# Second layer norm's routing in a bank of its own and an iteration later, and early row maxima ahead of the products

### Which function is being tuned?

```python
# x: [8, 256, 128] f32; 16 heads of 8; 8 experts, F = 352, top 2
x = x + 0.5 * ffn(layernorm(x))
x = x + attn(layernorm(x))
x = x + 0.5 * ffn(layernorm(x))

def attn(x):
    q, k, v = split(x @ qkv_w.T)
    q, k = q * cos + rotate_half(q) * sin, k * cos + rotate_half(k) * sin
    s = einsum('bhqd,bhkd->bhqk', q, k) * SCALE
    s = s + where(j > i, 0.0, j - i) * slopes * 8.0
    return (softmax(s) @ v) @ proj_w.T + proj_b

def ffn(x):
    scores = softmax(x @ router_w)
    w, idx = top_k(scores, 2)
    h = gelu(x @ w1[e]) * (x @ v1[e]);  y = h @ w2[e]      # for every expert e
    return w[0] * y[idx[0]] + w[1] * y[idx[1]] + bias
```

### Which lines change?

The transposes, logits and ranks of the second layer norm go, for batches 0 to 5, to bank 2, which `scores_2` gives up: it now turns over two banks instead of three. The transposes move from slot 13 to slot 15, the copy and the logits from slots 14 and 15 to slots 0 and 1 of the next iteration, the top 2 to slot 2, ranks to slot 4, positions to slot 5. Batch 6's stand in the first four blocks of `blocks(1)`, and batch 7's work there moves four blocks later. GpSimd's scatters of a batch come after the next layer norm's statistics, but for the last iteration. In the blocks ahead of attention, VectorE takes the early row maxima before the product of up projections instead of after it.

```diff
@@ -182,6 +182,8 @@
         ysb = cut(2952, YS * P).rearrange("p (s d) -> p s d", s=YS)
         rc = cut(0, 2 * N).rearrange("p (s n) -> p s n", s=2)
         rsn = cut(512, 2 * N).rearrange("p (s n) -> p s n", s=2)
+
+        xT_r = cut(512, N)
         oT = cut(1024, 512)
         xT = cut(1536, N)
         att = cut(1792, N).rearrange("p (t d) -> p t d", t=TB)
@@ -262,12 +264,16 @@
 
         bank = [ctx.enter_context(nc.psum_tensor(f"bank{i}", [P, 512], F32)) for i in range(8)]
 
-        lg2, rank2 = bank[4][:, N:N + 16], bank[4][:, N + 32:N + 56].rearrange("p (t e) -> p t e", e=E)
+
+        def routing_of(b):
+            bk = bank[2] if b < SPLIT else bank[4]
+            return bk[:, 0:N], bk[:, N:N + 16], bk[:, N + 32:N + 56].rearrange("p (t e) -> p t e", e=E)
+
 
 
         up_a, up_v = [bank[0:1], [bank[0], bank[2]]], [bank[1:2], [bank[1], bank[5]]]
         psH, psX = [bank[2:4], [bank[6], bank[3]]], [bank[4], bank[7]]
-        psS1, psS2, psO, psD, psA = bank[5:7], bank[0:3], bank[3], bank[4], bank[7]
+        psS1, psS2, psO, psD, psA = bank[5:7], bank[0:2], bank[3], bank[4], bank[7]
         psY = bank[2:4]
 
         def routing_bank(c):
@@ -680,16 +686,17 @@
             for b in range(B):
                 if b + 2 < B:
                     project_bias(b + 2)
-                if b >= 2:
-                    scatter2(b - 2)
-                if b == B - 1:
-                    zero_scatter(1)
                 if b + 2 < B:
                     for step in range(3):
                         split_qk(b + 2, step)
+                if b == B - 1:
+                    scatter2(b - 2)
+                    zero_scatter(1)
                 if b >= 1:
                     number_pairs(b - 1)
                     rstd_of(2, b - 1, 2 * b - 2, TB)
+                if 2 <= b < B - 1:
+                    scatter2(b - 2)
                 if b + 3 < B:
                     rstd_of(1, b + 3, 2 * b + 6, TB)
                 if b == B - 2:
@@ -706,21 +713,23 @@
                                    allow_small_or_imprecise_dtypes=True).then_inc(numbered, 1)
                 if b >= 1:
                     copy_again(b - 1)
-            scatter2(B - 2)
             for n in range(FIRST[1], sum(NB)):
                 y_scatter(n)
                 i = n - FIRST[1]
                 if i == 0:
                     number_pairs(B - 1)
+                if 4 <= i < 6:
+                    scatter2(B - 2, [NT - 4 + i - 4])
+                if i == 5:
                     rstd_of(2, B - 1, 2 * B - 2, TB)
-                if i == 3:
+                if i == 7:
                     copy_again(B - 1)
-                if 8 <= i < 10:
-                    scatter2(B - 1, [NT - 2 + i - 8])
-                if i == 10:
+                if 12 <= i < 14:
+                    scatter2(B - 1, [NT - 2 + i - 12])
+                if i == 14:
                     zero_scatter(2)
-                if 12 <= i < 16:
-                    add_ffn_bias(1, i - 12)
+                if 16 <= i < 20:
+                    add_ffn_bias(1, i - 16)
 
 
         @block.scalar
@@ -792,12 +801,14 @@
 
             def last_attention(i):
 
-                if i == 1:
+                if i == 0:
+                    xT_copy(2, B - 2, xT_l, routing_of(B - 2)[0])
+                if i == 5:
                     aT_copy(B - 1)
-                if i == 4:
+                if i == 8:
                     ln2(B - 1)
-                if i == 5:
-                    xT_copy(2, B - 1, xT_l, psD[:, 0:N])
+                if i == 9:
+                    xT_copy(2, B - 1, xT_l, routing_of(B - 1)[0])
 
             def ln2(b):
                 if b >= 2:
@@ -873,7 +884,7 @@
                 if j % 4 == 0 and g >= RING:
                     act.wait_ge(pv_full, g - RING + 1)
                 nc.scalar.activation(probs[:, g % RING, kt, 2 * (hp % 2):2 * (hp % 2) + 2, :],
-                                     psS2[(b * 16 + j) % 3][:, :].rearrange("p (h n) -> p h n", h=2), exp).then_inc(exp_done, 1)
+                                     psS2[j % 2][:, :].rearrange("p (h n) -> p h n", h=2), exp).then_inc(exp_done, 1)
 
             def oT_copy(b, half):
                 act.wait_ge(pv_full, 4 * b + 2 * half + 2)
@@ -929,6 +940,8 @@
             for b in range(B):
                 for s in range(16):
                     attention_exp(b, s)
+                    if s == 0 and b >= 2:
+                        xT_copy(2, b - 2, xT_r, routing_of(b - 2)[0])
                     if s == shift(b) and b + 2 < B:
                         xT_copy(1, b + 2, xT, psA[:, 0:N])
                     if s == 1 + shift(b) and b + 2 < B:
@@ -952,8 +965,6 @@
                         ln2(b - 1)
                     if s == max_slot(b) and b + 1 < B:
                         max_row(b + 1, 1)
-                    if s == 14 and b >= 1:
-                        xT_copy(2, b - 1, xT, psD[:, 0:N])
                     if s == 15 and b + 3 < B:
                         ln_at(b + 3)
             oT_copy(B - 1, 1)
@@ -1141,6 +1152,9 @@
                 for n in range(first, last + 1):
                     if n > first:
                         hT_copy(r, n - 1)
+                        if r == 0:
+                            for i in s1_early(n - 1):
+                                row_max(0, i)
                     if n < last:
                         dve.wait_ge(gelu_done, n + 1)
                         dve.wait_ge(v_full, n + 1)
@@ -1160,26 +1174,33 @@
 
             def last_attention(i):
 
-                if i == 0:
-                    normalize(B - 1, 1)
+                lg2, rank2 = routing_of(B - 1)[1:]
                 if i == 1:
+                    route_max(1, B - 2, lg2)
+                    route_index(1, B - 2, lg2)
                     gates(1, 1, 0, slice(0, SPLIT * TB))
                 if i == 2:
+                    route_top(1, B - 2)
+                if i == 3:
+                    route_pos(1, B - 2, rank2)
+                if i == 4:
+                    normalize(B - 1, 1)
+                if i == 6:
                     attention_add(B - 1)
                     dve.wait_ge(x2_done, B)
                     ln_stats(2, 2 * B - 2, TB)
-                if i == 6:
+                if i == 10:
                     route_max(1, B - 1, lg2)
                     route_index(1, B - 1, lg2)
-                if i == 7:
+                if i == 11:
                     route_top(1, B - 1)
                     gates(1, 0, 4, slice(SPLIT * TB, NT))
-                if i == 8:
+                if i == 12:
                     route_pos(1, B - 1, rank2)
-                if i == 9:
+                if i == 13:
                     zero_rows(2)
-                if 10 <= i < 13:
-                    block_table(2, i - 10)
+                if 14 <= i < 17:
+                    block_table(2, i - 14)
 
             def between_blocks(n):
                 if n == 0:
@@ -1205,9 +1226,6 @@
                         rotate_sin(b)
                 for j in near_parts(n):
                     near_low(j // H, j % H)
-                if n:
-                    for i in s1_early(n - 1):
-                        row_max(0, i)
                 if n == 30:
                     max_low(0)
 
@@ -1343,12 +1361,16 @@
             for b in range(B):
                 for s in range(16):
                     if s == 2 and b >= 2:
-                        route_pos(1, b - 2, rank2)
-                    if s == 3 and b == B - 1:
+                        route_max(1, b - 2, routing_of(b - 2)[1])
+                        route_index(1, b - 2, routing_of(b - 2)[1])
+                        route_top(1, b - 2)
+                    if s == 5 and b >= 2:
+                        route_pos(1, b - 2, routing_of(b - 2)[2])
+                    if s == 6 and b == B - 1:
                         zero_rows(1)
-                    if 5 <= s < 8 and b == B - 1:
-                        block_table(1, s - 5)
-                    if s == 8 and b == B - 1:
+                    if 7 <= s < 10 and b == B - 1:
+                        block_table(1, s - 7)
+                    if s == 11 and b == B - 1:
                         gates(1, 0, 0, slice(0, SPLIT * TB))
                     if s == 9 and b >= 1:
                         attention_add(b - 1)
@@ -1376,11 +1398,6 @@
                         normalize(b, 0)
                     if s == 13 and b + 3 < B:
                         combined_stats(b + 3)
-                    if s == 15 and b >= 1:
-                        route_max(1, b - 1, lg2)
-                        route_index(1, b - 1, lg2)
-                        route_top(1, b - 1)
-            route_pos(1, B - 2, rank2)
             blocks(1)
             gates(1, 1, 4, slice(SPLIT * TB, NT))
             for b in range(SPLIT, B):
@@ -1517,18 +1534,26 @@
             def last_attention(i):
 
                 if i == 0:
+                    pe.wait_ge(rt[1], rt_at(1, B - 2, 0))
+                    pe.wait_ge(att_done, 4 * B - 2)
```

(44 more changed lines are left out.)

### What did one profiled run look like?

How to read it: one execution, slowest core, us unless ns; L and a number is a source line. 1 busy time by engine, 2 the same in 40 slices (tenths; PEclk the granted TensorE clock), 3 DMA queues, 4 the chain that set the end, 5 groups by cost and what they waited for, 6 DMA issues and landing times.

```text
span 497.1 us, 10906 instructions
## 1 busy us (share of the span) xinstructions
PE 436.4 (88%) x3447; PEld 365.2 (73%) x3447; DVE 318.2 (64%) x935; ACT 249.2 (50%) x585; POOL 237.1 (48%) x321
## 2 busy tenths in 40 slices
PE   1999988989888885998989898989788999999990
PEld 1878878878888763676867676767557988888880
DVE  3767879768656565285868686857436675554672
ACT  4745644454434544445565646464664554554441
POOL 7267796555442314044535353614244568643341
PEclk9999999989999999799999999999998999999996
DMA  8991121223220101121212111110022123223522
GB/s 232 294 123 54 51 76 46 71 67 89 73 72 22 51 22 44 43 65 34 54 53 55 52 52 37 49 35 23 14 86 64 54 63 113 60 60 91 160 75 79
DMA packets 50633, 35.51 MB, mean 71 GB/s; under 512 B 5754, under 2 KB 47706, under 8 KB 50538
## 3 DMA queue, kind: packets, MB, share of 16 engines
q1 hardware_dynamic: 45140, 23.90, 19.8%
q0 software_dynamic: 4784, 10.54, 6.2%
q10 hardware_dynamic: 656, 0.40, 0.3%
HBM read 15.37 MB, written 13.01 MB: 57 GB/s over the span
## 4 chain that ended last, share of the span: by engine, by line
PE 57%; DVE 8%; issue 7%; ACT 5%; POOL 4%; DMA 3%; ACTq 1%; SPq 1%; POOLq 0%; DVEq 0%
PE bank L1582 6%; PE bank L1485 6%; PE bank L1606 5%; PE bank L1478 5%; PE bank L1621 5%; PE bank L1467 4%; PE bank L1468 3%; PE bank L1469 3%; PE bank L1585 3%; PE bank L1586 3%; PE bank L1609 2%; PE bank L1610 2%; POOL yp L538 2%; PE bank L1457 2%; DVE nm L1260 2%
## 5 line engine op out<-in xcount | busy, mean ns | idle before, releaser
L538 POOL DMA_INDIRECT yp<-scr,dest x77 | 76.6, 995 | 91.4 <-ACT scr L768 63.4
L1260 DVE TENSOR_REDUCE nm<-bank 128x2 f32<-128x512 f32 x128 | 83.7, 684 | 42.4 <-PE bank L1586 40.9
L875 ACT ACTIVATE stage<-bank 128x512 f32<-128x512 f32 x128 | 75.2, 596 | 67.2 <-PE bank L1610 66.1
L1485 PE MATMUL bank<-wd,scr 128*128 (+1 forms) x462 | 64.5, 276 | 1.3 <-ACT scr L761 1.3
L1467 PE MATMUL bank<-wu,xbT 128*128 x154 | 62.7, 407 | 2.1 <-DVE xbT L1126 1.8
L1134 DVE COPY scr<-bank 128x256 f32<-128x256 f32 x77 | 32.5, 422 | 47.9 <-PE bank L1478 46.7
L1485 PEld LDWEIGHTS bank<-wd,scr 128*128 128x128 f32 (+1 forms) x462 | 60.2, 191 | 1.8 <-issue 1.7
L1582 PE MATMUL bank<-qk_rows 126*128 126x256 bf16 x256 | 50.3, 278 | 5.5 <-DVE nm L1260 5.2
L781 ACT ACTIVATE scr<-bank 128x352 f32<-128x352 f32 x77 | 35.7, 464 | 33.3 <-PE bank L1469 32.9
L1606 PE MATMUL bank<-qk_rows 128*128 128x256 bf16 x256 | 50.0, 277 | 2.4 <-DMA qk_rows<-wd 1.9
L1469 PE MATMUL bank<-wu,xbT 128*128 x154 | 50.6, 329 | 0.0
(11 more groups left out here) (218 smaller groups left out, 954.5 us busy)
## 6 DMA issues: line engine op xcount, KB each, us to landing
qk_rows<-lev SPq DMA_DIRECT2D x96, 64.0 KB
scr<-xs SPq DMA_DIRECT2D x77, 64.5 KB
stage<-yp SPq DMA_DIRECT2D x8, 256.0 KB, 4.0
scr<-yp SPq DMA_DIRECT2D x6, 256.0 KB, 3.2
stage<-in_w SPq DMA_DIRECT2D x8, 176.0 KB, 4.4
stage<-in_v SPq DMA_DIRECT2D x8, 176.0 KB, 5.1
xs<-qk_rows SPq DMA_DIRECT2D x3, 451.5 KB, 11.6
yp<-scr,dest POOLq DMA_INDIRECT x77
```

What stands on the lines that cost most here:

```text
L538: nc.gpsimd.indirect_dma_start(out=yp[PHASE[n]][:, :], out_offset=bass.IndirectOffsetOnAxis(ap=dest[:, n:n + 1], axis=0), in_=ysb[:, n % Y ...
L875: nc.scalar.activation(probs[:, g % RING, kt, 2 * (hp % 2):2 * (hp % 2) + 2, :], psS2[(b * 16 + j) % 3][:, :].rearrange("p (h n) -> p h n" ...
L1260: nc.vector.tensor_reduce(nm[:, qt, 2 * hp:2 * hp + 2], psS1[i % 2][:, :].rearrange("p (h n) -> p h n", h=2), AX.X, ALU.max, negate=True). ...
L1485: i = nc.tensor.matmul(ph[n % len(ph)][:, 3 * P:4 * P], hTs[0:w, n % 2, k * P:(k + 1) * P], wd[0:w, bass.ds(experts[n], 1), k, :].rearrang ...
```

### How fast was the old version?

| what | before |
|---|---|
| time, median of 3 | 500.82 us |
| profiled execution, its own time | 498.95 us |
| its span | 497.1 us |
| granted TensorE clock, mean | 0.978 |
| TensorE busy (matmuls) | 436.4 us (88%) |
| VectorE busy | 318.2 us (64%) |
| ScalarE busy | 249.2 us (50%) |
| GpSimd busy | 237.1 us (48%) |
| TensorE busy in 281 to 306 us (one attention iteration) | 23.52 of 25.00 us |
| TensorE busy in 354.1 to 372 us (the last one) | 14.99 of 17.90 us |
| TensorE busy in 377 to 482 us (blocks after attention) | 103.33 of 105.00 us |

### Faster or slower?

The kernel now needs 1.3% more time.

The changed kernel took 507.46 us (median of 10 runs, 504.21 to 513.62), against 500.48 us for the kernel before in the same jobs: a ratio of 1.013 (95% interval 1.0092 to 1.0167). It is slower by 7.0 us in the medians and by 6.5 us at that ratio. Two of the ten times, 512.3 and 513.62 us, and one of four in the last experiment, 503.1 us, fell in a slower state of the chip with a lower clock, and the ratios leave such runs out while the medians in us do not. The profiled execution took 508.57 us, with a span of 506.7 us and a mean granted clock of 0.972.

The account below looks back on a forecast made before the run. The prediction took TensorE to lead where the change acts. From 500.8 us it took 3.0 ahead of attention and 0.5 in attention, and added 1.0 behind: 498.3 us, 8 times in 10 between 494.5 and 502.5.

Parts of the forecast that it names:

- The sum for attention: Attention: removed waits of 4.9 and 3.8 us, nearly all given back by two score banks; 0.5 us gained over six iterations.
- Early maxima: Expert blocks ahead of attention: maxima taken before the products free the bank sooner; 3.0 us gained of about 3.8 us waits.
- Two banks instead of three: Attention scores: score 15 waits for exponential 13, not 12, giving back nearly all of the 8.7 us of removed waits.
- The way to the other side: Attention and scatters: two banks cost 0.7 us net per iteration, later scatters 3 us, giving 503 us; slower by over 0.3%: 0.19.
- the turn to these blocks: Turn to the last blocks: scatters 3 to 4 us later, against about 2.5 us of TensorE's tail; 1.0 us lost.

Follow-up runs that it names:

- the last experiment: The changed kernel with positions of batches 0 to 4 in slot 12, scatters at the iteration's end, batch 7's statistics ahead of batch 6's scatters: 495.9 us, ratio 0.9898.

### Why was the prediction wrong?

The forecast was 498.3 us, 2.5 us under the 500.8 us that it started from, with 8 chances in 10 between 494.5 and 502.5. The change was slower: 507.46 against 500.48 us in the same jobs, a ratio of 1.013.

**The main cause.** The change gained 4.9 us ahead of attention and lost more than twice that to the order of small operations on two engines that were not the bottleneck. On VectorE, the positions (a few small operations that give each routed token its place) came to stand between the row maxima for which TensorE waits. On GpSimd, scatters came to stand ahead of layer norm statistics for which ScalarE waits. One kernel put both back in order: positions behind the row maxima, a batch's scatters at the end of the iteration, and batch 7's statistics ahead of batch 6's scatters, with the bank, the early maxima and the later routing kept. It took 495.9 us, ratio 0.9898 (0.9844 to 0.9953) to the kernel before, where the changed kernel's was 1.013. The early maxima made alone gave 0.9891 (0.9841 to 0.9941), so all the rest of the change, in good order too, gained nothing that can be measured.

Two steps of the forecast failed. The sum for attention priced only the loss of a bank against the waits removed, a gain of 0.5 us, where iterations 2 to 5 lost 7.7 us in the traces. And the blocks behind attention had no term at all, where they lost 7.0 us. The first four points take the terms in turn.

1. **Early maxima: right, and too small.** I counted 3.0 of the 3.8 us for which TensorE waited on maxima between the first blocks, and took off the rest for the products, which come later. Made alone, this part took 4.9 us off (494.73 against 499.62 us). All 3.8 us of waits were gone, and a wait of 0.4 us on a product came. In the changed kernel the lead at the start of attention was 4.9 us too; the part of it beyond the removed waits was not traced to a cause.

2. **Two banks instead of three: right, and not the cause.** I said that score 15 of an iteration would now wait for exponential 13, and that this would give back nearly all that the removed waits for the layer norm and the logits gave. Two banks alone in the kernel before took 499.97 against 499.62 us. In the changed kernel's iterations 2 to 5 the removed waits were 5.9 us, and 4.5 us on exponentials came in their place. But I made this the whole of attention's sum, a gain of 0.5 us, and those four iterations lost 7.7 us in the trace. The way to the other side that I named, 503 us, had the banks cost 0.7 us in each of six iterations and the scatters 3 us; taken as they stand these terms add to 505.0 us (500.8 - 3.0 + 4.2 + 3.0), and neither of them is what happened.

3. **What attention's sum lacked: small work among the maxima, and scatters ahead of a layer norm.** I took the moved routing as free on VectorE, busy 64% of the span. In slots 2 to 11 it is not free, since the two banks of the scores for the maxima wait for VectorE. The positions came to stand right behind the rotation, whose result starts GpSimd's split of q and k. In each of the four iterations a VectorE product of 32 elements that reads two operands from on-chip memory then took 1.22 or 1.23 us instead of 0.19, and ended with GpSimd's operation (290.70 against 290.65 us). A row maximum started 4.19 us after the one before it had ended, and TensorE waited 1.2 us. On GpSimd, the scatters stood ahead of the numbers for the layer norm in slot 15, and ScalarE idled up to 0.95 us for them.
   The runs price each. At a clock of 1.00 the four iterations took 107.8 us with both orders as in the change, and 105.8 us with the scatters at the end of the iteration. There ScalarE's idle time in front of that layer norm fell from 2.4 to 0.7 us in all, while the product stayed at 1.23 us and TensorE's waits on maxima at 4.8 us. With the positions behind the row maxima as well they took 101.9 us, against 101.2 before: the product took 0.19 us, and the waits on maxima were gone. So the positions cost 3.9 us and the scatters 2.0 us. The changed kernel's own trace had 109.0 us there, with one fall of the clock.
   That two operations were held against each other is read from their common end in the trace. The Trainium skill, SBUF — State Buffer, "SBUF: two separate sides", states that a VectorE operation with two inputs from SBUF and a GpSimd operation that reads SBUF exclude each other for a whole instruction; the trace agrees, with 0.19 us alone and 1.22 us beside the split.

4. **Behind attention: a loss counted rightly, and the term that was missing.** I priced the turn to these blocks at 1.0 us lost, because batch 5's later scatters would hold up batch 6's layer norm. That came: the scatters began 6.9 us into iteration 7 instead of 2.5, ScalarE idled 1.6 us in front of the layer norm, and iteration 7 to the first gelu behind it took 21.9 us instead of 20.5. I saw that a layer norm can hang behind scatters on GpSimd, but looked only at batch 6. For batch 7 the diff itself puts the statistics behind batch 6's four scatters. ScalarE stood 4.48 us for them, TensorE 3.6 us, and the granted clock was 0.72 over the next 6 us; the stretch lost 7.0 us, for which the sum had nothing. With the statistics in front of the scatters it took 108.0 us instead of 113.1, and with the positions moved too, 109.1 instead of 114.2. Of the 7.0 us, 2 to 3 remain, for which batch 6's own transposes, logits and ranks, which stand in this stretch now, are the likely cause; that was only argued.

5. **How firm this is.** Neither mend alone is clear of the noise in the whole time. The statistics alone took 507.03 us (ratio 1.016, 1.0102 to 1.0219), the positions with the scatters alone 503.31 us (1.0107, 1.0028 to 1.0185), the scatters alone 505.76 us (1.0112, 1.0068 to 1.0156), and all three intervals hold the changed kernel's 1.013. Both mends together are clear of it (0.9898, 0.9844 to 0.9953). What each is worth rests on its stretch in the traces, one trace for each kernel: 5.1 us twice for the statistics, 7.2 and 6.6 us for the positions with the scatters. The lone gains, 4.2 and 0.4 us in the medians, add to less than the 11.6 us of both; the spans of the traces add better, 6.6 and 3.7 against 12.4 us. Why the medians do not add was not settled. A fall of the clock went with 1.2 to 2.3 us in these traces and comes in some executions and not in others, as told below; that it is part of the answer is likely, and was not shown.

### What carries over to other kernels?

When work moves to another place in a program order, ask on every engine that takes part what now stands behind it, and not only what it costs there: a few small operations of an engine that is half idle can sit between the bottleneck and its release. When scatters or other long, patient work share a queue with a short result that others wait for, put the short result first. When parts of a change are independent, time each alone: here the part worth 4.9 us was hidden under two losses, and the larger part of the edit turned out to be worth nothing. And when stretches of two traces are compared, count the instructions up to each mark, because a mark one slot off moves 1 to 4 us from one stretch to the next.

### What did the runs show of the hardware?

- A VectorE product of 128x32 elements took 0.19 us, and 1.22 to 1.23 us in four cases in which a GpSimd `tensor_tensor` of 1.27 us ran at the same time. In the kernel before, the one-hot compare of the same size took 0.63 to 0.65 us in three iterations and 0.19 in the others. In iteration 4 it started at 280.42 and ended at 281.07, beside a GpSimd addition that ran from 280.28 to 281.02 us.
- In the changed kernel, waits of TensorE of 1.88 us in front of a score at 304.07 us, and of 3.6 us before 405.8 us, came just ahead of stretches at a lower granted clock (0.57 over 304 to 308 us, 0.72 over 405 to 411 us). The kernel before ran at 1.00 over 304 to 308 us. The Trainium skill, TensorE: Matmul & The Clock Gate, "Part 1: The HAM clock gate (the "warmup" mystery)", says that TensorE runs at 1.2 GHz unless activity releases it; these stretches agree, with a clock of 0.5 in 408 to 410 us.
- A wait does not settle whether the clock falls. The same wait of 1.9 us, ending at 174.6 us in the changed kernel and at 174.5 us with batch 7's statistics moved, was followed by 1.00 in the first and by 0.5 over 174.6 to 178.0 us in the second. With the early maxima alone the clock was 0.5 over 275.1 to 278.5 us after waits of 1.0 and 0.5 us, which the kernel before had too, without a fall. The four iterations took 104.1 us there, with two such falls, against 101.2.
